# K and Q copied into their stacked rows without the round trip through HBM

## What was changed

Each copy of a part becomes one DMA from SBUF to SBUF: copy m of K goes to rows m, m+8, ..., m+120 of `kst`, since rows are now ordered by dimension and then copy (the host orders the projections' columns to match, and the two rows of the maxima are 62 and 63 of each half). That is 6 DMAs a block for K and 12 for Q, in place of 3 + 2 and 3 + 2 (in block 0 9 and 9); the scratch tensors go. In block 0, ACT's queue issues two of the K copies and six of the Q copies. GpSimd's clears of `vst` 0 and 1 and of slot 2 come later, the statistics of block 1 earlier, and V of block 0 is projected later. The diff's declarations of semaphores are left out.

```diff
 SLOTS = 3
 EXPANDED = 1
 PER_BLOCK = NJ * KT
-K_READ = [96 if k < EXPANDED else 32 for k in range(NB)]
-Q_READ = [48 if k < EXPANDED else 16 if k < SLOTS else 32 for k in range(NB)]
+COPIES = 6
+MOVED = 16 * COPIES
 SLOT_SET = (2, CLEARS - 1, CLEARS - 1)
...
     for piece in range(4):
         add(-24, "clear", 1, piece)
-    add(-20.5, "clear", 0, 4)
-    add(-13, "clear", 1, 4)
-    for piece, step in enumerate((-7.5, -6.5, -5, -4, -3)):
+    add(-7, "clear", 0, 4)
+    add(-5, "clear", 2, 0)
+    add(-3, "clear", 1, 4)
+    for piece, step in ((1, -2.5), (2, -1), (3, 0), (4, 1)):
         add(step, "clear", 2, piece)
-    add(-2, "clear", SLOTS, 0)
+    add(3, "clear", SLOTS, 0)
     for k, (layer, b) in enumerate(BLOCKS):
...
-            add(s, "stats", k, 0)
+            add(s if k != 1 else -24.5, "stats", k, 0)
...
-            add(s + (2 if k > 1 else 0.5), "norm", k, 0)
+            add(s + (2 if k > 1 else 0.5 if k == 0 else 0), "norm", k, 0)
...
-        add(s + (4.5 if k > 1 else 3), "write_k" if k >= EXPANDED else "move_k", k, 0)
+        for t in range(2):
+            add((s + 4.5 + t if k > 1 else s + 3 if k == 0 else (-9.5, -5)[t]), "move_k", k, t)
         if layer == 0:
             q = s + (5.5 if k > 1 else 3.5)
             add(q, "proj_q", k, 0)
             add(q, "split_q", k, 0)
-            add(q + (2 if k > 1 else 0.5), "write_q" if k >= EXPANDED else "move_q", k, 0)
+            for t in range(2):
+                add((q + 2 + 1.5 * t if k > 1 else q + 0.5 if k == 0 else (-4.5, -0.5)[t]), "move_q", k, t)
             add(s + 4 if k > 1 else -5 + k, "add_bo", k, 0)
-        v = max(s + 5, free + 1) if k >= EXPANDED else -17
+        v = max(s + 5, free + 1) if k > 1 else (-5, 2)[k]
         add(v, "proj_v", k, 0)
         add(v + 1, "proj_v", k, 1)
-        if k >= EXPANDED:
-            add(max(s + 6.5, free) if k > 1 else -4.5, "read_k", k, 0)
-            if layer == 0:
-                add(max(s + 9, free) if k > 1 else -4, "read_q", k, 0)
...
-            add(proj_q + (1 if k in (0, 4) else 2.5), "write_q", k1, 0)
-            add(max(proj_q + (3 if k in (0, 4) else 4), free), "read_q", k1, 0)
+            for t in range(2):
+                add(proj_q + (1 if k in (0, 4) else 2.5) + 1.5 * t, "move_q", k1, t)
...
-        def k_rows(k, upper, lo, n):
-
-            row = 64 * upper + DH * lo
-            return kst[k % SLOTS][row:row + DH * n, :, :].rearrange("r h c -> r (h c)")
-
-        def k_kept(k, upper, lo, n):
-
-            half = 8 * SK
-            return k_scratch[k, lo:lo + n].rearrange("p (d h) c -> (p d) (h c)", d=DH)[:, half * upper:half * upper + half]
-
-        def q_rows(k, upper, lo, n):
-
-            row = 64 * upper + DH * lo
-            return qst[k % SLOTS][row:row + DH * n, 8 * upper:8 * upper + 8, :].rearrange("r h c -> r (h c)")
-
-        def q_kept(k, upper, lo, n):
-
-            half = 8 * S
-            return q_scratch[k, lo:lo + n].rearrange("p (d h) c -> (p d) (h c)", d=DH)[:, half * upper:half * upper + half]
-
-        def move_q(eng, k):
-
-            eng.wait_ge(slot_set[k], SLOT_SET[k])
-            for part in range(3):
-                if part == 0:
-                    wait_emptied(eng, ("proj_q", k, 0))
-                else:
-                    eng.wait_ge(q_split, 2 * k + part)
-                lo, n = ((0, 3), (3, 2), (5, 1))[part]
-                eng.dma_start(q_scratch[k, lo:lo + n].rearrange("p r c -> r p c"),
-                              q_parts[:, part:part + 1, :].broadcast_to([128, n, S])).then_inc(q_part_in[k][part], 16)
-            read_half(eng, k, 0)
-
-        def read_half(eng, k, upper):
-
-            for part, (lo, n) in enumerate(((0, 3), (3, 2), (5, 1))):
-                eng.wait_ge(q_part_in[k][part], 16)
-                eng.dma_start(q_rows(k, upper, lo, n), q_kept(k, upper, lo, n)).then_inc(q_read[k][upper], 16)
+        def spread_k(eng, k, part, copies):
+
+            for m in copies:
+                eng.dma_start(kst[k % SLOTS][m:128:DH, :, :], k_parts[:, part, :]).then_inc(k_moved[k], 16)
+
+        def spread_q(eng, k, upper, part, copies):
+
+            for m in copies:
+                eng.dma_start(qst[k % SLOTS][64 * upper + m:64 * upper + 64:DH, 8 * upper:8 * upper + 8, :],
+                              q_parts[64 * upper:64 * upper + 64, part, :]).then_inc(q_moved[k][upper], 16)
+
+        def slot_free(eng, k):
+
+            if k >= SLOTS:
+                eng.wait_ge(st_filled, 2 * PER_BLOCK * (k - SLOTS + 1))
+            else:
+                eng.wait_ge(slot_set[k], SLOT_SET[k])
...
-            def expand_k(k, part):
-
-                lo, n = ((5, 1), (3, 2), (0, 3))[part]
-                sp.wait_ge(k_part_in[k][part], 16)
-                for upper in range(2):
-                    sp.dma_start(k_rows(k, upper, lo, n), k_kept(k, upper, 0, n)).then_inc(k_read[k], 16)
-
...
                     if kind == "load_second":
-                        sp.wait_ge(k_read[0], K_READ[0])
+                        sp.wait_ge(k_moved[0], MOVED)
                         for upper in range(2):
-                            sp.wait_ge(q_read[0][upper], Q_READ[0])
+                            sp.wait_ge(q_moved[0][upper], MOVED)
...
                     elif kind == "move_k":
-                        sp.wait_ge(slot_set[k], SLOT_SET[k])
-                        for part in range(3):
-                            if part == 0:
-                                wait_emptied(sp, ("proj_k", k, 0))
-                                wait_emptied(sp, ("proj_k", k, 1))
-                            elif part == 1:
+                        slot_free(sp, k)
+                        if t == 0:
+                            for h in range(2):
+                                wait_emptied(sp, ("proj_k", k, h))
+                            spread_k(sp, k, 0, (0, 3, 5) if k >= EXPANDED else (5,))
+                        else:
+                            if k < EXPANDED:
                                 for half_done in k_halved:
                                     sp.wait_ge(half_done, k + 1)
                             else:
-                                expand_k(k, 0)
-                                sp.wait_ge(k_split, 2 * k + 2)
-                            sp.dma_start(k_scratch[k, part], k_parts[:, part, :]).then_inc(k_part_in[k][part], 16)
-                        expand_k(k, 1)
-                        expand_k(k, 2)
+                                sp.wait_ge(k_split, NTH[("split_k", k, 1)] + 1)
+                            spread_k(sp, k, 1, (1, 4))
+                            sp.wait_ge(k_split, NTH[("split_k", k, 1)] + 1)
+                            spread_k(sp, k, 2, (2,))
                     elif kind == "move_q":
-                        sp.wait_ge(slot_set[k], SLOT_SET[k])
-                        read_half(sp, k, 1)
-                    elif kind == "write_k":
-                        sp.wait_ge(k_split, NTH[("split_k", k, 1)] + 1)
-                        for lo, n in ((0, 3), (3, 2), (5, 1)):
-                            sp.dma_start(k_scratch[k, lo:lo + n].rearrange("p r c -> r p c"), k_parts[:, 0:n, :]).then_inc(k_written, 16)
-                    elif kind == "write_q":
-                        wait_emptied(sp, ("proj_q", k, 0))
-                        for part, (lo, n) in enumerate(((0, 3), (3, 2), (5, 1))):
-                            if part:
-                                sp.wait_ge(q_split, 2 * NTH[("split_q", k, 0)] + part)
-                            sp.dma_start(q_scratch[k, lo:lo + n].rearrange("p r c -> r p c"),
-                                         q_parts[:, part:part + 1, :].broadcast_to([128, n, S])).then_inc(q_written, 16)
-                    elif kind == "read_k":
-                        layer, b = BLOCKS[k]
-                        old = k - SLOTS if k >= SLOTS else None
-                        if old is not None:
-                            sp.wait_ge(st_filled, 2 * PER_BLOCK * (old + 1))
-                        else:
-                            sp.wait_ge(slot_set[k], SLOT_SET[k])
-                        sp.wait_ge(k_written, 48 * (NTH[("write_k", k, 0)] + 1))
-                        for upper in range(2):
-                            sp.dma_start(k_rows(k, upper, 0, 6), k_kept(k, upper, 0, 6)).then_inc(k_read[k], 16)
-                    elif kind == "read_q":
-                        layer, b = BLOCKS[k]
-                        old = k - SLOTS if k >= SLOTS else None
-                        if old is not None:
-                            sp.wait_ge(st_filled, 2 * PER_BLOCK * (old + 1))
+                        slot_free(sp, k)
+                        n = 2 * NTH[("split_q", k, 0)]
+                        if k >= SLOTS:
+                            row = 64 * t + 64 - 2
                             sp.wait_ge(zeros16_set, 1)
-                            for upper in range(2):
-                                row = 64 * upper + 6 * DH
```

(58 more changed lines are left out.)

## The program it belongs to

```python
def _L1_xattn_ref(q, k, v, mask, w_q, b_q, w_k, b_k, w_v, b_v, w_o, b_o):
    Q = (q @ w_q.T + b_q).reshape(b, -1, 16, 8).transpose(0, 2, 1, 3)
    K = (k @ w_k.T + b_k).reshape(b, -1, 16, 8).transpose(0, 2, 1, 3)
    V = (v @ w_v.T + b_v).reshape(b, -1, 16, 8).transpose(0, 2, 1, 3)
    scores = jnp.einsum('bhqd,bhkd->bhqk', Q, K) / np.sqrt(D_K)
    scores = jnp.where(mask == 0, -jnp.inf, scores)
    attn = jax.nn.softmax(scores, axis=-1)
    out = jnp.einsum('bhqk,bhkd->bhqd', attn, V)
    return out.transpose(0, 2, 1, 3).reshape(b, -1, 128) @ w_o.T + b_o
...
x = x + _L0_xattn_ref(ctx_1024, ctx_1024, _layernorm(x), ...)
x = x + _L0_ffn_ref(_layernorm(x), ...)
x = x + _L1_xattn_ref(_layernorm(x), ctx_1024, ctx_1024, mask, ...)
x = x + _L1_ffn_ref(_layernorm(x), ...)
```

## The kernel as it stood

| what | value |
|---|---|
| median of 3 runs | 316.61 us (315.39 to 318.33) |
| profiled execution, its own time | 316.08 us |
| its span in the trace | 314.3 us |
| PE busy | 266.9 us (85%) |
| DVE, ACT, POOL busy | 253.8, 215.9, 103.0 us |
| PE busy from 10 to 20 us | 0.34 us |
| PE busy from 20 to 35 us | 12.68 us of 15 |
| PE busy from 35 to 260 us | 215.7 us of 225 |
| HBM read, written | 13.38 MB, 9.57 MB |
| DMA queue q1 | 19,568 packets, 22.45 MB, 27.3% of 16 engines |

### Profiler output for the unedited kernel

One profiled execution on the slowest core, in us unless ns is written; L12 is line 12 of the kernel. 1 busy time (PEld: TensorE's weight loads), 2 busy tenths in 40 slices (PEclk: granted clock), 3 DMA queues, 4 the chain that ended last, 5 costly groups with the idle time before them and its releaser, 6 DMA issues.

```text
span 314.3 us, 14666 instructions
## 1 busy us (share of the span) xinstructions
PE 266.9 (85%) x6218; PEld 179.6 (57%) x6218; DVE 253.8 (81%) x683; ACT 215.9 (69%) x457; POOL 103.0 (33%) x219
## 2 busy tenths in 40 slices
PE   3348899999899989998999899989999998877522
PEld 1113477566566658666665566767677655643211
DVE  5238999979989988889899999997798997373683
ACT  3013498869778867866788868787667868794543
POOL 6858745107434843362234003623011011000200
PEclk9999999999999999999999999999999999999555
DMA  4754985600731462335034500352100000000000
GB/s 134 200 120 151 201 258 163 145 5 29 176 82 33 120 139 53 106 104 104 5 88 123 104 5 4 105 104 71 55 5 4 3 5 3 19 4 3 8 8 19
DMA packets 20804, 24.09 MB, mean 77 GB/s; under 512 B 2404, under 2 KB 18052, under 8 KB 19972
## 3 DMA queue, kind: packets, MB, share of 16 engines
q1 hardware_dynamic: 19568, 22.45, 27.3%
q10 hardware_dynamic: 1172, 0.72, 1.0%
HBM read 13.38 MB, written 9.57 MB: 73 GB/s over the span
## 4 chain that ended last, share of the span: by engine, by line
PE 60%; DVE 13%; ACT 8%; issue 7%; DMA 6%; POOL 5%; SPq 0%; DVEq 0%; ACTq 0%; POOLq 0%
PE st L957 20%; PE pv L1013 14%; PE sm L957 12%; PE side L957 9%; DVE masked L770 3%; ACT probs L626 3%; DMA qst<-max_rows 2%; DMA q_scratch<-q_parts 2%; ACT o_raw L633 2%; DMA qst<-q_scratch 1%; DVE row_max L767 1%; DVE y L905 1%; PE side L1110 1%; PE side L1067 1%; DVE bn L788 1%
## 5 line engine op out<-in xcount | busy, mean ns | idle before, releaser
L626 ACT ACTIVATE probs<-st 128x512 f32<-128x512 f32 x256 | 149.0, 596 | 49.0 <-PE st L957 46.8
L957 PE MATMUL sm<-kst,qst 128*32 128x512 bf16 x1024 | 109.9, 386 | 12.2 <-DMA qst<-q_scratch 9.7
L957 PE MATMUL st<-qst,kst 128*32 128x256 bf16 x2048 | 109.6, 273 | 1.3 <-issue 1.2
L767 DVE TENSOR_REDUCE row_max<-sm 128x1 f32<-128x512 f32 x128 | 81.7, 682 | 18.3 <-PE sm L957 17.6
L770 DVE CUSTOM_DVE_ANT_0 masked<-sm,mask_max 128x512 bf16<-128x512 f32 x128 | 84.6, 686 | 11.7 <-PE sm L957 10.2
L957 PEld LDWEIGHTS st<-qst,kst 128*32 128x32 bf16 x2048 | 67.1, 96 | 34.6 <-ACT probs L626 2.5
L1013 PE MATMUL pv<-probs,vst 128*32 128x256 f32 x1024 | 82.6, 383 | 3.6 <-ACT o_raw L633 2.3
L957 PE MATMUL st<-mask_exp,id 128*32 128x512 bf16 x512 | 55.5, 380 | 3.5 <-ACT probs L626 2.3
L957 PEld LDWEIGHTS sm<-kst,qst 128*32 128x32 bf16 x1024 | 35.5, 97 | 20.2 <-issue 12.5
L1013 PEld LDWEIGHTS pv<-probs,vst 128*32 128x32 f32 x1024 | 32.5, 109 | 16.7 <-ACT o_raw L633 8.2
L583 POOL CAST max_parts<-row_max 128x8 bf16<-128x8 f32 x32 | 7.1, 222 | 91.1 <-DVE row_max L770 67.9
(11 more groups left out here) (128 smaller groups left out, 324.4 us busy)
## 6 DMA issues: line engine op xcount, KB each, us to landing
kst<-k_scratch SPq DMA_DIRECT2D x14, 384.0 KB, 5.5
k_scratch<-k_parts SPq DMA_DIRECT2D x7, 384.0 KB, 2.6
qst<-q_scratch SPq DMA_DIRECT2D x14, 192.0 KB, 5.1
k_scratch<-k_parts SPq DMA_DIRECT2D x7, 256.0 KB, 3.0
q_scratch<-q_parts SPq DMA_DIRECT2D x7, 192.0 KB, 2.8
k_scratch<-k_parts SPq DMA_DIRECT2D x10, 128.0 KB, 2.7
q_scratch<-q_parts SPq DMA_DIRECT2D x7, 128.0 KB, 2.5
ctx_sb<-ctxT SPq DMA_DIRECT2D x2, 256.0 KB, 2.8
```

The source lines that it names most:

```text
L626: nc.scalar.activation(probs[step % NP][:, 2 * odd:2 * odd + 2, :], st[half % NST][:, :, :], ACT.Exp, scale=SCALES[layer]).then_inc(exp_do ...
L767: nc.vector.tensor_reduce(m_out, sm[count % NSM][:, :], X, ALU.max).then_inc(max_taken, 1)
L957: ins = nc.tensor.matmul(out[c:c + 32], lhsT[:, c:c + 32], rhs, start=start, stop=stop)
```

## On the chip

The edit saved 1.5% of the run time.

| | before | changed |
|---|---|---|
| median, same chip | 317.47 us (315.39 to 318.97, 4 runs) | 310.73 us (310.21 to 313.41, 4 runs) |
| profiled execution, own time and span | 316.08, 314.3 us | 310.21, 308.3 us |
| HBM read, written | 13.38, 9.57 MB | 3.94, 0.52 MB |
| queue q1 | 19,568 packets, 22.45 MB, 27.3% | 18,772 packets, 13.53 MB, 16.0% |

The ratio is 0.985, 95% interval 0.981 to 0.989: faster, by 1.1 to 1.9%. The spans differ by 6.0 us.

The account below looks back on a forecast made before the run. The prediction took the head to bound the kernel, where the first scores wait for both hops of Q. Its sum was 316.6 - 4.3 (head) - 0.8 (middle) = 311.5 us, range 308.5 to 315.

Parts of the forecast that it names:

- the first: Head, block 0: without the second hop the first scores start near 15.7 instead of 19.98 us, 4.3 us less.
- the second: Twelve steps after the first scores, paced by VectorE's row maxima and GpSimd, whose work shrinks slightly: the gain is carried through.
- the third: Middle of the kernel: halved traffic may shorten the one 6.00 us landing of the maxima, about 0.8 us more.
- Nothing that merely frees DMA engines there shows in the time: From 35 to 260 us: PE is busy 215.7 of 225 us, so freeing DMA engines alone gains nothing.
- The way to the other side: Block 0 hardly earlier, small DMAs of the maxima delayed half a microsecond or more in most blocks: 319 us.

## Looking back

### Why the prediction was right

The time (310.73 us, forecast 311.5) and its direction were right, in part by luck. Of the three steps of the sum the first was right in kind and 1.1 us too small; the second, that the gain is carried through, failed; the third was a third of its size. The forecast had 4.3 us from the head and 0.8 us from the middle. The traces show 3.4 and 2.4 us: one error of 0.9 us too much and one of 1.6 us too little, which cancelled in part.

**The cause.** The kernel's span is 6.0 us shorter for two reasons.

First, block 0's K and Q reach their rows by one hop: the first scores start at 14.59 instead of 19.98 us. With block 0 alone sent through HBM again the kernel took 314.89 us instead of 310.73, and ended its last unit 4.34 us later. The earlier start pays only together with the new order of GpSimd's work: one hop with the old order took 316.28 us (0.9949 of the time before, 0.9913 to 0.9984) and had lost all of its early start by the end of the second unit; the new order with two hops took 317.29 us (1.0031, 0.9996 to 1.0067); both together 310.73 (0.985). This part is shown by experiments.

Second, 2.4 us are won between units 14 and 19 (of 0 to 31). All five kernels in which every block after the first copies directly win 2.4 us there against the kernel before. With the new order but all blocks through HBM the kernel wins 0.2 us, and with blocks 2 to 7 through HBM 0.6 us. Of the 2.4 us, 0.8 are a landing of the maxima that no longer takes 6.00 us, and 1.4 a stall of PE that is gone. That these go with the direct copies is what the traces agree on; what in the copies does it (bytes, size of the DMAs, the second hop itself) was not separated.

**"The first scores start near 15.7 us, 4.3 us less."** Right in mechanism; they started at 14.59 us. Two sizes were off. The queue was quicker: a K copy took SP 0.56 to 0.65 us where 0.84 was counted (four of them span 3.23 us, from 7.04 us, with 0.7 us of waiting for a split in between), so the third of SP's Q copies ended its issue at 12.36 us and not 12.8. And the landing was counted from the end of the issue, where the profile counts it from its start: 11.78 us plus 2.67 us gives 14.45, as measured. That 2.67 us for a copy of 32 KB agrees with the 2.7 us taken from writes of 128 KB is luck: they are two different transfers. A Q copy took SP 0.58 to 0.70 us, near the 0.6 counted; on ACT, six took 4.77 us, 0.8 us each.

**"GpSimd's work shrinks slightly, so the gain is carried through."** This step failed, twice. The order of the clears is no trifle: without it VectorE waits 3.71 us for the scale of block 1's normalisation, which GpSimd computes after clearing `vst` until 18.6 us, and later 3.70 us for x. And with it the gain still shrinks, from 5.99 us at the first transposed scores to 4.87 us at the end of the first unit and 3.81 us at the end of the second. In the second of these drops falls a wait of VectorE of 1.51 us for a load of x that SP issued behind six Q copies; the first has no cause that was found. Ahead of both, the first row maximum started at 15.99 us, 1.4 us after the first scores began (0.7 us in the kernel before), since VectorE's normalisation of block 1 took 3.62 us for one 128x128 instruction where the median is 0.35. The prediction had counted the new copies' issues as a cost of block 0 and had not followed SP's queue into block 1.

Whether the shrinking is owed to SP alone isn't settled. With the loads put ahead of the Q copies the wait for x went, but PE waited 2.46 us for maxima stuck behind those copies (311.37 us); with half of the copies on ACT's queue the x load moved by 0.9 us only (310.27 us). Both edits together weren't tried.

**"Nothing that merely frees DMA engines there shows in the time", and yet "about 0.8 us more" in the middle.** Too small: 2.4 us. The 6.00 us landing of the maxima was worth 0.8 us as counted (the lead grew from 4.97 to 5.78 us there). The rest is the stall of 1.22 us near 148 us that the waits put down as "issue", no semaphore having ended it; the lead grew by 1.4 us at it. The sum had no term for it. The trace of the kernel before shows what came just ahead of its end, a late fetch of instructions. Three views: the DMA queues from 142 to 146 us (packets, MB, share of the 16 engines), the same from 146.7 to 148.2 us, and PE's row:

```profile
q1 hardware_dynamic: 112, 0.76, 98.5%
```

```profile
q8 instruction: 1, 0.02, 5.8%
```

```profile
149.58 0.40 PE L957 MATMUL st<-qst,kst 128*32 128x256 bf16 x8 [1.22 <-issue]
```

Two K copies of 384 KB out of HBM filled the DMA engines. The fetch of 16 KB on queue q8 started at 146.77 us, 8.3 us after the one before it, and ended at 148.17 us; PE went on 1.4 us later. In the changed kernel the corresponding fetch started at 139.58 us, 5.2 us after the one before it, and PE passed the same matmul at 144.8 us without a stop. With the new order alone the fetch was late again (7.7 us after the one before it, ended at 151.16 us) and PE stood still until 152.41 us. So the stall goes with a late fetch. That the large K copies made the fetch late is argued from the order of events; no run isolates it.

**The way to the other side** (slow DMAs to spread rows, and 18 issues a block in the way of the maxima, 319 us) had one false half and one half that was close. The K copies to rows 8 apart landed in 2.5 us, where the write of as many bytes to HBM took 2.7. But with 24 issues a block from the third block on, the kernel took 328.34 us, and PE waited 7.1 us for maxima; it waited another 7.8 us for ScalarE, mostly since that kernel also held ScalarE until the second hop had landed. So the danger on SP's queue is real, and its price alone was not measured.

The page "Perfetto Trace Analysis" of the Trainium skill, under "What 'DMA-bound' means", names the issuing engine's sequencer, solid with DMA slices, as a bound of its own, apart from the DMA engines. The trace agrees that the two go apart: SP's row is solid from 27.1 to 38.5 us while the 16 DMA engines are busy less than half of the time (0.46 in the window from 27 to 38.5 us). That it bounds the kernel there is not shown, as taking six copies off SP left the time as it was (310.27 us).

### What to carry to other kernels

Removing a hop pays where nothing else can run beside it, in the first block; but before the sum is written, follow every engine that the earlier start will now find unready, in program order: here the order of the clears on GpSimd decided whether the time fell by 1.5% or by 0.5%. Count the issues on a DMA queue as work of that queue, at their measured length, and look for the small, urgent DMAs and loads behind them. Where the profile names a stall of PE "issue", look for the fetch of instructions just ahead of its end. If it came late in a stretch of heavy DMA traffic that the change takes away, the stall belongs in the sum. And read a landing time from the start of its issue, or the last issue is counted twice.

### What the runs showed of the hardware

The issue of a copy costs its queue about as much at 32 KB as at 128 KB. K copies and Q copies of the changed kernel on SP (ns, min/median/max, first and last start):

```profile
L351 SPq DMA_DIRECT2D kst<-k_parts x46: 544/598/2180, 7.0 to 195.6; - x46
```

```profile
L356 SPq DMA_DIRECT2D qst<-q_parts x90: 582/592/1663, 10.4 to 219.3; - x90
```

PE can stand still for a late fetch of instructions. In the traces of all eight kernels, PE stopped ten times for over 0.3 us between 20 and 290 us with no semaphore to end it ("issue"). Nine of these stops ended 1.22 to 1.52 us after the newest 16 KB fetch on queue q8 had ended, the tenth 2.05 us after it. Each trace has 49 such fetches, their starts some 5 us apart in the middle of the kernel; ahead of the stall near 148 us it was 8.3 us.

A small VectorE instruction was held up ten times its length by GpSimd's clears. Forms and durations of the normalisation in the changed kernel (ns, min/median/max), and what ran then:

```profile
L745 DVE TENSOR_SCALAR xq<-res,moments,rstd x16: 314/345/3616, 5.5 to 204.6; 128x128 f32<-128x128 f32 x16
```

```profile
12.29 1.84 POOL L485 MEMSET kst<- 128x1024 f32 x2
...
12.38 3.68 DVE L745 TENSOR_SCALAR xq<-res,moments,rstd 128x128 f32<-128x128 f32 x2 [1.16 <-POOL rstd L528]
...
14.07 1.85 POOL L488 MEMSET qst<- 128x1024 f32 x2
```

The four clears ran from 12.29 to 15.92 us and the instruction ended with them, at 16.0 us. Each of the six kernels with the new order shows this, with 2.72 us in four of them and 3.62 us in two; in the two with the old order, where no clear runs beside it, the longest took 0.83 us. "Trainium Architecture — The Big Picture" in the Trainium skill, under "What this means for kernel authors", says that VectorE and GpSimd share one port pair of SBUF, locked by one of them at a time rather than split; the trace agrees, with 3,616 ns for what took 345 in the median.

The granted clock followed a gap in the head: in the kernel with one hop and the old order PE was busy 0.76 us of the 2 us from 42 us and 0.14 us of the 2 us from 44 us, and in the next 2 us the mean clock was 0.59 of 2.4 GHz, so most of that stretch ran at 1.2 GHz. In the changed kernel PE was busy throughout from 44 to 48 us and its clock was 1.00.
